# Two adjacent layer normalisations issued as one interleaved stream of 32 chunks, with a new order on ScalarE

**Profile.** How to read it: one execution, slowest core, us unless ns; L and a number is a source line. 1 busy time by engine, 2 the same in 40 slices (tenths; PEclk the granted TensorE clock), 3 DMA queues, 4 the chain that set the end, 5 groups by cost and what they waited for, 6 DMA issues and landing times. The chain is left out here.

```text
span 1994.5 us, 43394 instructions
## 1 busy us (share of the span) xinstructions
PE 1620.8 (81%) x15064; PEld 646.9 (32%) x15064; DVE 1355.7 (68%) x1937; ACT 1348.5 (68%) x2690; POOL 1293.0 (65%) x1462
## 2 busy tenths in 40 slices
PE   6699997887999969867776777677776586599999
PEld 2255554224555522312221222222221122233332
DVE  4488885335888841498999999999999624422221
ACT  6588886665888866767766677677765377455555
POOL 4756662336676640389999999999999622255554
PEclk9899998998999989967677667777665699799999
DMA  2000000000000000256655566556655000255553
GB/s 77 4 6 5 8 5 3 1 1 5 8 6 8 3 2 1 53 130 134 143 120 117 134 136 133 116 124 133 137 126 115 22 0 1 48 114 124 112 117 82
DMA packets 61896, 130.36 MB, mean 65 GB/s; under 512 B 19264, under 2 KB 38528, under 8 KB 59392
## 3 DMA queue, kind: packets, MB, share of 16 engines
q1 hardware_dynamic: 61696, 127.73, 28.6%
HBM read 110.27 MB, written 17.44 MB: 64 GB/s over the span
## 5 line engine op out<-in xcount | busy, mean ns | idle before, releaser
L1449 POOL TENSOR_TENSOR mb_hc<-mb_hst,mb_crep 128x396 f32<-128x396 f32 x512 | 516.0, 1026 | 40.6 <-DVE mb_hst L1405 36.8
L1405 DVE TENSOR_TENSOR_SCAN mb_hst<-mb_da,mb_carry,mb_dr 128x396 f32<-128x396 f32 x448 | 465.3, 1039 | 0.0
L1269 ACT ACTIVATE mb_da<-mb_rep,a_t 128x396 f32<-128x396 f32 x512 | 304.6, 619 | 153.6 <-DVE mb_hst L1405 146.4
L1391 DVE TENSOR_TENSOR mb_dr<-mb_rep,mb_brep 128x396 f32<-128x396 f32 x512 | 287.6, 562 | 6.0 <-issue 5.9
L1219 PE MATMUL mb_ysum<-mb_hc,pack_mamba 128*32 128x396 f32 x1024 | 161.0, 713 | 109.8 <-POOL mb_hc L1449 109.3
L1649 ACT ACTIVATE me_hid<-me_ps,pack_moe 128x396 f32<-128x396 f32 x256 | 137.1, 587 | 124.9 <-PE me_ps L1586 124.9
L462 POOL TENSOR_TENSOR at_km<-at_kf,pack_base 128x784 f32<-128x784 f32 x128 | 192.3, 1513 | 44.1 <-ACT at_kf L707 42.8
L1637 POOL TENSOR_TENSOR me_xm<-y,me_spread 128x396 f32<-128x396 f32 x128 | 130.5, 1026 | 130.6 <-PE me_ps L1586 80.1
L1207 PE MATMUL mb_brep<-mb_bc,pack_mamba 32*128 32x396 f32 x256 | 157.2, 703 | 30.9 <-DVE mb_dr L1391 30.4
L869 DVE TENSOR_TENSOR at_scores<-at_scores,bias 128x784 f32<-128x784 f32 x128 | 125.5, 981 | 78.4 <-PE at_scores L557 75.9
L737 ACT ACTIVATE at_pt<-at_tp 98x512 f32<-98x512 f32 x256 | 137.4, 588 | 30.0 <-PE at_tp L569 29.9
(11 more groups left out here) (215 smaller groups left out, 3096.0 us busy)
## 6 DMA issues: line engine op xcount, KB each, us to landing
mb_rep<-dt_rows SPq DMA_DIRECT2D x128, 396.0 KB, 6.8
mb_crep<-c_rows SPq DMA_DIRECT2D x128, 198.0 KB, 8.4
me_spread<-c_rows SPq DMA_DIRECT2D x32, 792.0 KB, 8.1
dt_rows<-mb_dtu SPq DMA_DIRECT2D x32, 396.0 KB, 2.4
out_dram<-me_tok SPq DMA_DIRECT2D x32, 99.0 KB
tx_w<-txt_w_dram SPq DMA_DIRECT2D x12, 129.0 KB, 2.1
pack_swin<-swin_dram SPq DMA_DIRECT2D x2, 649.5 KB, 6.0
pack_mamba<-mamba_dram SPq DMA_DIRECT2D x1, 1040.5 KB, 8.6
```

Of the source, the lines that this page charges most:

```text
L1269: act.activation(da[:, g % DAB, :], rep[:, k % 2, w % 4, 0, :], ACT.Exp, scale=p["A"][:, w:w + 1]).then_inc(decay, 1)
L1391: dve.tensor_tensor(dr[g % DRB][:, :CH], rep[:, k % 2, w % 4, 1, :], brep[g4 % 2][:, :CH], ALU.mult).then_inc(driven, 1)
L1405: dve.tensor_tensor_scan(hst[:, g % HSB, :], da[:, g % DAB, :], dr[g % DRB][:, :CH], before, ALU.mult, ALU.add).then_inc(scanned, 1)
L1449: pool.tensor_tensor(hc[:, g % HCB, :], hst[:, g % HSB, :], crep[:, k % 2, w // 4, :], ALU.mult).then_inc(hc_done, 1)
```

**Old kernel.**

| what | value |
|---|---|
| profiled execution, its span | 1996.44 us, 1994.5 us |
| PE / DVE / ACT / POOL busy share of the span | 81% / 68% / 68% / 65% |
| patch-embedding norm, ACT table load to the next one | 18.70 to 46.49 us |
| first norm of block 0, likewise | 46.49 to 72.04 us |
| second state-space norm (with `plus`), likewise | 1667.04 to 1698.01 us |
| norm ahead of the experts, likewise | 1698.01 to 1724.85 us |
| centring matmuls reading `y`, min / median / max | 492 / 504 / 919 ns |

**Computes.**

```python
def _layernorm(x, g, b):
    m = x.mean(-1, keepdims=True)
    v = ((x - m) ** 2).mean(-1, keepdims=True)
    return (x - m) * jax.lax.rsqrt(v + 1e-05) * g + b
...
t = _layernorm(t, pe_ng, pe_nb)          # image tokens
for i, shift in enumerate((0, SHIFT)):
    ...
    t = _swin_block(t, p, shift, rpi, amask)   # starts with h = _layernorm(x, p['n1g'], p['n1b'])
...
y = _layer_norm(x + ssm, ln1_g, ln1_b)   # in the state-space branch
ffn = gelu(gelu(y @ fc1_w.T + fc1_b) @ fc2_w.T + fc2_b)
return _layer_norm(y + ffn, ln2_g, ln2_b)
...
h = h + _L0_attn_ref(...)                # adds the result of the norm above
h = h + _L0_ffn_ref(_layernorm(h, axis=-1), ...)
```

**Modification.** A call now takes one norm or two. With two, the chunks of both form one list of 32 items: the first norm runs five chunks ahead, then the two alternate. TensorE centres a chunk of the second norm only after GpSimd has finished that chunk of the first. Every third item of the list is squared by ScalarE, in all norms, the one with `plus` too. ScalarE's order within an iteration becomes exponential (item i-4), logarithm (i-3), square (i); it was square, logarithm, exponential. VectorE's becomes multiply, gain and bias, copy; the last two were the other way round. The four norms that stand alone run through the same function. The small copy into `rank_all` moves ahead of the last pair.

```diff
+
+
+    def __init__(self, src, dst, gamma=None, beta=None, plus=None):
+        self.src, self.dst, self.gamma, self.beta, self.plus = src, dst, gamma, beta, plus
+        self.affine = gamma is not None
+
+
+def crossed_norms(core, *norms):

@@ -102,23 +110,31 @@
     nc = core.nc
     U = 4
     UX, UV, LAG = 6, 2, 3
+    AHEAD = 5
...
-    def by_scalar(c):
-        return plus is not None or c % 3 == 0
-
...
+    if len(norms) == 1:
+        items = [(norms[0], c) for c in range(NCH)]
+    else:
+        items = []
+        for c in range(NCH + AHEAD):
+            if c < NCH:
+                items.append((norms[0], c))
+            if c >= AHEAD:
+                items.append((norms[1], c - AHEAD))
+    N = len(items)
+    B, squared_by_scalar, squared_by_pool, BN, BA = core.norm_counts
+
+    def on_scalar(i):
+        return i % 3 == 0
+
...
+                for i in range(N + LAG):
+                    v = i - LAG
+                    if i < N:
+                        norm, c = items[i]
+                        pe.wait_ge(scaled, CREDIT + B + i + 1 - UX)
+                        if norm is not norms[0]:
+                            first = items.index((norms[0], c))
+                            if norms[0].plus is not None:
+                                pe.wait_ge(added, CREDIT + added_by[first])
+                            else:
+                                pe.wait_ge(normed, CREDIT + normed_by[first])
                     if v >= 0:
-                        if by_scalar(v):
+                        if on_scalar(v):
                             pe.wait_ge(scalar_squared, CREDIT + scalar_squares[v])
                         else:
                             pe.wait_ge(pool_squared, CREDIT + pool_squares[v])
...
             def _(dve):
-                for c in range(NCH + 6):
-                    v = c - 5
-                    if 0 <= v < NCH:
+                for i in range(N + 6):
+                    v = i - 5
+                    if 0 <= v < N:
+                        norm, c = items[v]
                         dve.wait_ge(rstd, CREDIT + B + v + 1)
-                        if affine:
-                            dve.wait_ge(normed, CREDIT + BN + v + 1 - U)
-                        dve.tensor_tensor(sc[:, v % U, :] if affine else cols(dst, v), xc[:, v % UX, :CH],
-                                          rs[:, v % U, :], ALU.mult).then_inc(scaled, 1)
-                    if c < NCH and not by_scalar(c):
-                        dve.wait_ge(centre_mm, CREDIT + B + c + 1)
-                        dve.wait_ge(pool_squared, CREDIT + pool_squares[c] - (U - 1))
-                        dve.tensor_copy(xs[:, (pool_squares[c] - 1) % U, :], xc[:, c % UX, :CH]).then_inc(copied, 1)
-                    v = c - 6
-                    if plus is not None and 0 <= v < NCH:
+                        if norm.affine:
+                            if v >= U and items[v - U][0].affine:
+                                dve.wait_ge(normed, CREDIT + normed_by[v - U])
+                            dve.tensor_tensor(sc[:, v % U, :], xc[:, v % UX, :CH], rs[:, v % U, :], ALU.mult).then_inc(scaled, 1)
+                        else:
+                            dve.tensor_tensor(cols(norm.dst, c), xc[:, v % UX, :CH], rs[:, v % U, :],
+                                              ALU.mult).then_inc(scaled, 1)
+                    v = i - 6
+                    if 0 <= v < N and items[v][0].plus is not None:
...
-                for c in range(NCH + 4):
-                    if c < NCH and by_scalar(c):
-                        act.wait_ge(centre_mm, CREDIT + B + c + 1)
-                        act.wait_ge(var_mm, CREDIT + B + c + 1 - U)
-                        act.activation(sq[:, c % U, :], xc[:, c % UX, :CH], ACT.Square).then_inc(scalar_squared, 1)
-                    v = c - 3
-                    if 0 <= v < NCH:
-                        act.wait_ge(var_mm, CREDIT + B + v + 1)
-                        act.wait_ge(rstd, CREDIT + B + v + 1 - U)
-                        act.activation(lg[:, v % U, :], var[:, v % UV, :CH], ACT.Ln, bias=core.eps[:, :]).then_inc(logged, 1)
-                    v = c - 4
+                for i in range(N + 4):
+                    v = i - 4
                     if v >= 0:
                         act.wait_ge(logged, CREDIT + B + v + 1)
                         act.wait_ge(scaled, CREDIT + B + v + 1 - U)
                         act.activation(rs[:, v % U, :], lg[:, v % U, :], ACT.Exp, scale=-0.5).then_inc(rstd, 1)
+                    v = i - 3
+                    if 0 <= v < N:
+                        act.wait_ge(var_mm, CREDIT + B + v + 1)
+                        act.wait_ge(rstd, CREDIT + B + v + 1 - U)
+                        act.activation(lg[:, v % U, :], var[:, v % UV, :CH], ACT.Ln, bias=core.eps[:, :]).then_inc(logged, 1)
+                    if i < N and on_scalar(i):
+                        act.wait_ge(centre_mm, CREDIT + B + i + 1)
+                        act.wait_ge(var_mm, CREDIT + B + i + 1 - U)
+                        act.activation(sq[:, i % U, :], xc[:, i % UX, :CH], ACT.Square).then_inc(scalar_squared, 1)
...
             def _(pool):
-                for c in range(NCH + 5):
-                    if c < NCH and not by_scalar(c):
-                        xs_c = xs[:, (pool_squares[c] - 1) % U, :]
-                        pool.wait_ge(copied, CREDIT + pool_squares[c])
-                        pool.wait_ge(var_mm, CREDIT + B + c + 1 - U)
-                        pool.tensor_tensor(sq[:, c % U, :], xs_c, xs_c, ALU.mult).then_inc(pool_squared, 1)
-                    v = c - 5
-                    if affine and v >= 0:
-                        if plus is not None:
-                            pool.wait_ge(normed, CREDIT + BN + v + 1)
-                            pool.tensor_tensor(cols(plus, v), cols(plus, v), out[:, v % U, :], ALU.add).then_inc(added, 1)
+                for i in range(N + 5):
+                    if i < N and not on_scalar(i):
+                        xs_c = xs[:, (pool_squares[i] - 1) % U, :]
+                        pool.wait_ge(copied, CREDIT + pool_squares[i])
+                        pool.wait_ge(var_mm, CREDIT + B + i + 1 - U)
+                        pool.tensor_tensor(sq[:, i % U, :], xs_c, xs_c, ALU.mult).then_inc(pool_squared, 1)
+                    v = i - 5
+                    if v >= 0 and items[v][0].affine:
+                        norm, c = items[v]
+                        if norm.plus is not None:
+                            pool.wait_ge(normed, CREDIT + normed_by[v])
+                            pool.tensor_tensor(cols(norm.plus, c), cols(norm.plus, c), out[:, (added_by[v] - 1) % U, :],
+                                               ALU.add).then_inc(added, 1)
                         else:
                             pool.wait_ge(scaled, CREDIT + B + v + 1)
-                            pool.tensor_scalar(cols(dst, v), sc[:, v % U, :], gamma, beta, ALU.mult,
+                            pool.tensor_scalar(cols(norm.dst, c), sc[:, v % U, :], norm.gamma, norm.beta, ALU.mult,
                                                ALU.add).then_inc(normed, 1)
...
             text = Text(core, ctx, ins["txt_w"], g["final_gb"], g["emb_dv"], txt[:, :, :])
             opening(core, ins, packs, g, text, eps_t, y, swins, ssm)
-            crossed_norm(core, y, x, g["pe_g"], g["pe_nb"])
             for i, (sw, _, _) in enumerate(swins):
-                crossed_norm(core, x, y, sw["g1"], sw["n1"])
+                into_swin = Norm(x, y, sw["g1"], sw["n1"])
+                if i == 0:
+                    crossed_norms(core, Norm(y, x, g["pe_g"], g["pe_nb"]), into_swin)
+                else:
+                    crossed_norms(core, into_swin)
                 attention(core, y, x, sw, i == 1, text)
...
-            crossed_norm(core, y, y, p["ln1_g"], p["ln1_b"])
+            crossed_norms(core, Norm(y, y, p["ln1_g"], p["ln1_b"]))
             mlp(core, y, p["fc1"], p["b_fc1"], p["fc2"], p["b_fc2"], y, y, True, False)
-            crossed_norm(core, y, y, p["ln2_g"], p["ln2_b"], plus=x)
             rank_all = core.sb(moe_life, "rank_all", [P, P], BF16)
             with nc.Block() as block:
                 @block.vector
                 def _(dve):
                     dve.wait_ge(moe_in, 16)
                     dve.tensor_copy(rank_all[:, :], moe["rank"]).then_inc(made, 1)
-            crossed_norm(core, x, y)
+            crossed_norms(core, Norm(y, y, p["ln2_g"], p["ln2_b"], plus=x), Norm(x, y))
             core.rank_all, core.pairs, core.tie_wins = rank_all[:, :], moe["pairs"], moe["tie_wins"]
```

More of the change, by code:

```diff
@@ L92, in ps @@
         return ctx.enter_context(self.nc.psum_tensor(name, shape, dt))
-def crossed_norm(core, src, dst, gamma=None, beta=None, plus=None):
+class Norm:
+    def __init__(self, src, dst, gamma=None, beta=None, plus=None):
+        self.src, self.dst, self.gamma, self.beta, self.plus = src, dst, gamma, beta, plus
```

(44 more changed lines are left out.)

**Effect.** Faster: a run takes 1.1% less time than it did.

The changed kernel takes 1974.74 us in the median of four runs (1973.43 to 1980.01), the kernel before 1997.59 us; the ratio is 0.9889 (95% interval 0.9867 to 0.9911). The profiled execution takes 1975.86 us, its span is 1974.1 us against 1994.5.

The account below looks back on a forecast made before the run. The prediction took a ring of waits, with no engine full, to bound the norms. Gains of 5 us (lone norms), 5.5 us (first pair) and 10.5 us (last pair) add to 21 us: 1976 us, range 1969 to 1985.

Parts of the forecast that it names:

- the last pair: Norm with the addition joined to the next: fill 7.5, bubble 2, 31 items at 1.17 and handover, about 47 against 57.8 us.
- the main mechanism: ScalarE's exponential put first lets the norms' waits advance three chunks in about the same latency, near 0.9 to 1.0 us each.
- the lone norms: Four norms standing alone: about ten chunks each at 1.22 to 1.25 us instead of 1.33 to 1.45, 5 us together.
- the first pair: First two joined norms: one drain and refill saved, less a start-up bubble, 53.3 to about 48 us, 5.5 us gained.
- The ring of waits: Inside a norm, TensorE, logarithm, multiply and buffer release set the pace: 2.66 us for two chunks, 1.33 each.
- a drain and refill of 6.5 us: Between the first pair's norms, VectorE's multiplies end at 45.23 and resume at 51.73; joining loses this 6.5 us.
- a start-up bubble of some 1.5 us: In the first pair, the second norm's first chunk needs GpSimd's result only six items back, costing some 1.5 us.
- 2 us of bubble: Bubble allowance in the last pair's forecast of about 47 us, beside fill 7.5 and 31 items at 1.17.
- The way to a slower kernel: TensorE's matmuls at 0.92 us instead of 0.5 in the long streams: 1.75 us per item, about 2011 us; slower 0.02.

**Why the prediction was right, and where it missed.**

The total was forecast as 1976 us with a range of 1969 to 1985, and 1974.74 was measured. The direction and the main mechanism were right. Two terms, the lone norms and the last pair, were mis-sized in opposite directions, and one step failed for the first pair. That the total came so close is in part luck, as the errors cancelled.

**Main cause.** The kernel became faster because ScalarE now runs the exponential of the previous chunk ahead of the logarithm of the next one, and the square last. With only ScalarE's old order put back (square, logarithm, exponential), all else of the change kept, the kernel took 2001.71 us, 1.0020 times the time before (1.0009 to 1.0031). With only the exponential moved back behind the logarithm it took 1996.08 us, 0.9995 times. With only the square moved back to the front it took 1985.69 us, 0.9942 times: about half of the gain stays. Joining the norms is secondary: with the two pairs issued as single norms again but the new order kept, the kernel still took only 1981.63 us, 0.9920 times the time before. In the last pair, though, it takes both: 57.81 us before, 59.91 joined with the old order, 56.28 as single norms with the new order, 49.43 with both. That pair also has its squares shared out differently and VectorE's steps in a new order; neither was run alone.

**The ring of waits.** The prediction said that a norm ran at 1.33 us per chunk and up to 0.4 us more behind a square, because a multiply frees the buffer for TensorE, whose step releases a logarithm that an already possible exponential has to stand behind, so that the ring advances two chunks; and that with the exponential first it would advance three. The runs bear out the first half: with the exponential behind the logarithm two chunks take 2.66 us and the logarithm waits 0.28 to 0.35 us for TensorE. With it ahead, ScalarE runs without a wait at 1.13 us per chunk; since its own work then sets the pace, no run shows how many chunks the ring would advance.

**The lone norms: mis-sized.** Forecast were 5 us for four of them, 1.2 us each; measured were 9.5 (2.6, 2.8, 2.6 and 1.5). The forecast let GpSimd limit the new order at 1.22 us per chunk and counted ten chunks of a norm. Both figures were off. In all four norms ScalarE goes from the first logarithm to the last without a wait, at 1.13 us per chunk over all fifteen steps, where these steps took 1.23 to 1.26 us in the mean before. In the first norm of block 1 that is 1.93 us of the 2.82 gained; the first logarithm comes 0.35 us sooner after the table load, and the last is followed by 0.54 us less. GpSimd, idle for 4.00 us within that norm before and for 1.25 after, is nearly full too, but it is not ahead of ScalarE in the chain: for the last chunk it still waits 0.37 us for a multiply that comes behind ScalarE's last exponential.

**The first pair: the step that failed.** Forecast were 48 us from 53.3, on the reasoning that joining saves a drain and refill of 6.5 us at the price of a start-up bubble of some 1.5 us. Measured were 50.55 us, and as two single norms with the new order the pair takes 48.99: joined at this distance it was 1.6 us longer. A chunk of the second norm stands only 6 places behind its chunk of the first, at the end of the stream as much as at the start, and the forecast counted the start alone. VectorE lost 3.04 us in one gap near the start and 3.13 in one near the end. With the first norm ten chunks ahead instead of five, which leaves 11 places at both ends, both gaps are gone, the pair took 44.15 us and the kernel 1967.74.

TensorE's clock had a part in this. TensorE stood still for 2.54 us up to 28.58 us; the granted clock from 28 to 34 us was 0.50, the 1.2 GHz level, and its matmuls took 0.81 to 0.92 us, against 0.49 to 0.54 from 34.67 us on, at a granted clock of 1.00 (the 2.4 GHz level) until the second gap. With ten chunks ahead the clock stayed at 1.00 from 28 to 36 us. With five ahead and only the square moved back to the front it stayed at 1.00 as well, in spite of a wait of 2.30 us at the same place, and the pair took 48.83 us. So the 1.6 us that the joined pair lost cannot be put down to the waits alone; how they and the clock share it is not shown.

The Trainium skill, in "TensorE: Matmul & The Clock Gate", Part 1, names 1.2 and 2.4 GHz as the two states of the array's clock and says that the slow one is the default, which activity releases. The trace agrees in that the clock was low behind the gap of 2.54 us and returned to 1.00 while matmuls ran without a break.

**The last pair: mis-sized likewise.** Forecast were 47 us from 57.8 with 2 us of bubble; measured were 49.43. TensorE waited 3.11 us for GpSimd's addition near the start and then 0.67 and 1.08 us more, 4.9 in all; with the first norm ten chunks ahead the pair took 45.88. Here joining pays, 6.9 us against the two norms issued singly in the new order: alone, the norm with the addition gives GpSimd 26.1 us of work and takes 31.74 us.

So 4.5 us too little on the lone norms and 4.8 us too much on the pairs cancelled: 21 us were forecast and 20.4 came between the profiled executions. The way to a slower kernel that the prediction named, TensorE at 0.92 us per matmul through both streams, came true for some microseconds at the ends only. Its price of 1.75 us per item was also too high: where the clock was low and TensorE did not pause, two items took 2.66 us (28.58 to 31.24), 1.33 each. The 2011 us worked out from it left the lone norms' gain out.

**What to carry to other kernels.**

In a software pipeline each engine executes its list in order, so within an iteration put first what is ready first: the step of the oldest chunk, whose input was made an iteration ago, and last the step that waits for this iteration's work elsewhere. To find such a ring, follow one buffer from its release round to the next release and count how many chunks it advances; its latency divided by that count is the pace, however low every engine's busy share is. Once the ring is out of the way, each engine's own list is the next limit: here ScalarE ran without a wait at 1.13 us per chunk, and GpSimd was idle for only 1.25 us in a norm. When two dependent streams are interleaved, check the distance between producer and consumer at both ends of the stream, not only in the middle: 11 places instead of 6 took another 7.0 us off here.

**What the runs showed of the hardware that had not been expected.**

An activation that reads the result of the one just ahead of it on ScalarE starts later than an independent one: in a lone norm after the change, logarithm to square was 0.47 us (425.86 to 426.33), logarithm to its own exponential 0.60 to 0.63 us (428.20 to 428.80, 427.13 to 427.76). It is not the exponential as such: in the same norm before, where an exponential follows the logarithm of a later chunk, it was 0.47 to 0.49 us (432.23 to 432.70, 434.88 to 435.37). The new order has this dependence in two chunks of three and still wins. The Trainium skill, in "ScalarE: Activation LUTs", "What ACT_TABLE_LOAD costs", gives about 93 ns of overlap between neighbouring activations; the trace agrees for the independent pair (0.57 us busy, the next 0.47 us later) and shows no overlap for the dependent one.

VectorE's gain-and-bias instruction in the norm with the addition took 0.60 us in the mean before, where GpSimd only added; with GpSimd squaring as well it took 0.77 us in the joined last pair and 0.83 us with that norm alone. No run isolated why.
